# Gated last layer: top-32 taken on the logits in PSUM, sums gathered by TensorE, layer normalisation read from PSUM

## What was changed

The logits' bias is now added by TensorE, as a matmul of a matrix whose row 0 is ones with the bias. VectorE selects on the logits where they stand in PSUM. ScalarE takes an exponential of all logits, and a second one of what is left after the selection; GpSimd subtracts the two. The in-branch is scaled by its reciprocal sum inside the transposition, which becomes a matmul with a diagonal matrix. TensorE also adds the output bias, x and the out-branch into bank 7, and both the statistics and the normalisation read bank 7. VectorE's list for tile t is now: four rounds of t (reciprocal of the sums ahead of the last), statistics of t-1. The two trips become one pass of 32 tiles (TT = 32), x comes through a ring of three batches, and the gelu goes batch by batch. The diff, without declarations and most removed lines:

```diff
-PER_TRIP = 4
-TT = PER_TRIP * NT
+TT = B * NT
+RINGX = 3
+GONE = -3e38
...
+        row0 = sb("row0", [P, P])
+        x = sb("x", [P, RINGX, NT, D])
+        xT = sb("xT", [P, RINGX, NC, S])
+        eleft = sb("eleft", [P, 4, D])
+        top1 = sb("top1", [P, 4, 8])
+        fulls = sb("fulls", [P, 2, D])
+        mmean = sb("mmean", [P, 2])
+        drsum = sb("drsum", [P, 2, P])
...
+        def units(t):
+            return [(2 * t + br) % 4 for br in range(2)]
         with nc.Block() as block:
             @block.sync
             def _(sp):
+                def load(b):
+                    if b >= RINGX:
+                        sp.wait_ge(in_full, NT * (b - RINGX + 1))
+                        sp.wait_ge(xs_done, NT * (b - RINGX + 1))
+                    sp.dma_start(xT[:, b % RINGX, :, :], scr["x5T"][b].rearrange("(c p) n -> p c n", p=P))\
+                        .then_inc(loaded[b % RINGX], 16)
+                    sp.dma_start(x[:, b % RINGX, :, :], scr["x5"].rearrange("(b t p) n -> b p t n", p=P, t=NT)[b])\
+                        .then_inc(loaded[b % RINGX], 16)
                 for b in range(B):
                     sp.dma_start(conv[:, :, b, :], scr["xc"][b]).then_inc(conv_in[b], 16)
...
                 sp.dma_start(w_lin[:, :, :], A["w_lin"]).then_inc(setup_in, 16)
                 sp.dma_start(gamma[:, :], A["gamma"]).then_inc(setup_in, 16)
                 sp.dma_start(beta[:, :], A["beta"]).then_inc(setup_in, 16)
...
                     sp.dma_start(b_lin[:, br, :], A["b_lin"][br:br + 1, :].to_broadcast([P, D])).then_inc(setup_in, 16)
                 sp.dma_start(b_out[:, :], A["b_ffn1"].rearrange("(a n) -> a n", a=1).to_broadcast([P, D]))\
                     .then_inc(setup_in, 16)
...
+                sp.dma_start(w[:, :, :], A["w_ffn1"].rearrange("(c p) n -> p c n", p=P)).then_inc(setup_in, 16)
+                for b in range(RINGX):
+                    load(b)
+                rows = out.rearrange("b (t p) n -> b t p n", p=P)
+                for t in range(TT):
+                    if t % NT == 2 and t // NT + RINGX - 1 < B and t >= NT:
+                        load(t // NT + RINGX - 1)
+                    sp.wait_ge(ln_done, t + 1)
+                    sp.dma_start(rows[t // NT, t % NT], z[:, t % 2, :]).then_inc(stored[t % 2], 16)
+                for i in range(2):
+                    sp.wait_ge(stored[i], 16 * TT // 2)
+            @block.tensor
+            def _(pe):
+                def lin(t):
+                    b, q = t // NT, t % NT
+                    if q == 0:
+                        pe.wait_ge(gelu_done, 2 * b + 2)
+                    for br in range(2):
+                        if t >= 2:
+                            pe.wait_ge(exp_done, 2 * (t - 2) + br + 1)
+                        pe.matmul(bank[units(t)[br]], row0[:, :], b_lin[:, br, :], start=True, stop=False)
+                        pe.matmul(bank[units(t)[br]], conv[:, br, b, q * P:(q + 1) * P], w_lin[:, br, :],
+                                  start=False, stop=True).then_inc(lin_full, 1)
+                def full(t):
+                    if t >= 2:
+                        pe.wait_ge(fulls_done, t - 1)
+                    b, q = t // NT, t % NT
+                    pe.wait_ge(loaded[b % RINGX], 32 * (b // RINGX + 1))
+                    for c in range(NC):
+                        mm = pe.matmul(bank[4 + t % 2], xT[:, b % RINGX, c, q * P:(q + 1) * P], w[:, c, :],
+                                       start=(c == 0), stop=(c == NC - 1))
+                    mm.then_inc(full_full, 1)
+                def turn(t):
+                    pe.wait_ge(drsum_done, t + 1)
+                    pe.wait_ge(xs_done, t + 1)
+                    if t >= 1:
+                        pe.wait_ge(xsT_out, t)
+                    for c in range(NC):
+                        mm = pe.matmul(bank[6][:, c * P:(c + 1) * P], xs[:, t % 2, c * P:(c + 1) * P],
+                                       drsum[:, t % 2, :], start=True, stop=True)
+                    mm.then_inc(xsT_full, 1)
+                def total(t):
+                    if t >= 1:
+                        pe.wait_ge(ln_done, t)
+                    pe.matmul(bank[7], row0[:, :], b_out[:, :], start=True, stop=False)
+                    pe.matmul(bank[7], ident[:, :], x[:, (t // NT) % RINGX, t % NT, :], start=False, stop=False)
+                    pe.wait_ge(zo_done, t + 1)
+                    pe.matmul(bank[7], ident[:, :], zo[:, t % 2, :], start=False, stop=False)
+                    pe.wait_ge(xsT_out, t + 1)
+                    for c in range(NC):
+                        mm = pe.matmul(bank[7], xsT[:, t % 2, c, :], w[:, c, :], start=False, stop=(c == NC - 1))
+                    mm.then_inc(in_full, 1)
+                pe.wait_ge(setup_in, 16 * 7)
+                pe.wait_ge(row0_done, 2)
+                for t in range(2):
+                    lin(t)
+                    full(t)
+                for t in range(TT):
+                    if t + 2 < TT:
+                        lin(t + 2)
+                        full(t + 2)
+                    turn(t)
+                    total(t)
+            @block.scalar
+            def _(act):
+                act.wait_ge(bn_ready, 1)
+                for b in range(B):
+                    for br in range(2):
+                        act.activation(conv[:, br, b, :], conv[:, br, b, :], ACT.Gelu, scale=bscale[:, br:br + 1],
+                                       bias=bshift[:, br:br + 1]).then_inc(gelu_done, 1)
+                def exp_all(t):
+                    act.wait_ge(nmax_done, t + 1)
+                    if t >= 2:
+                        act.wait_ge(zo_done, t - 1)
+                        act.wait_ge(xs_done, t - 1)
+                        act.wait_ge(rsum_ready, t - 1)
+                    for br, u in enumerate(units(t)):
+                        act.wait_ge(first_done, 2 * t + br + 1)
+                        act.activation(expv[:, u, :], bank[u], ACT.Exp, bias=nmax[:, u:u + 1],
+                                       accum_out=esum[:, u:u + 1]).then_inc(exp_done, 1)
+                def take_full(t):
+                    act.wait_ge(rsum_ready, t + 1)
+                    act.wait_ge(full_full, t + 1)
+                    u = units(t)[0]
+                    act.activation(fulls[:, t % 2, :], bank[4 + t % 2], ACT.Copy, scale=rsum[:, u:u + 1]).then_inc(fulls_done, 1)
+                    if t >= 2:
+                        act.wait_ge(xsT_full, t - 1)
+                    act.activation(drsum[:, t % 2, :], ident[:, :], ACT.Copy, scale=rsum[:, u + 1:u + 2]).then_inc(drsum_done, 1)
+                def exp_left(t):
+                    if t >= 2:
+                        act.wait_ge(sel_done, t - 1)
+                    for br, u in enumerate(units(t)):
+                        act.wait_ge(top_done, 2 * t + br + 1)
+                        act.activation(eleft[:, u, :], left[:, u, :], ACT.Exp, bias=nmax[:, u:u + 1]).then_inc(eleft_done, 1)
+                def turned(t):
+                    act.wait_ge(xsT_full, t + 1)
+                    if t >= 2:
+                        act.wait_ge(in_full, t - 1)
+                    act.activation(xsT[:, t % 2, :, :], bank[6].rearrange("p (c q) -> p c q", q=P), ACT.Copy)\
+                        .then_inc(xsT_out, 1)
+                def normalise(t):
+                    act.wait_ge(nmean_done, t + 1)
+                    if t >= 2:
+                        act.wait_ge(stored[t % 2], 16 * (t // 2))
+                    act.activation(z[:, t % 2, :], bank[7], ACT.Identity, scale=rstd[:, t % 2:t % 2 + 1],
+                                   bias=nmean[:, t % 2:t % 2 + 1]).then_inc(ln_done, 1)
+                for t in range(TT + 2):
+                    if t < TT:
+                        exp_all(t)
+                    if t >= 2:
+                        normalise(t - 2)
+                    if t < TT:
+                        take_full(t)
+                    if 1 <= t <= TT:
+                        turned(t - 1)
+                    if t < TT:
+                        exp_left(t)
             @block.vector
             def _(dve):
                 link = chain_of(dve, bn_step)
+                dve.memset(row0[:, :], 0.0).then_inc(row0_done, 1)
+                dve.wait_ge(row0_done, 1)
+                dve.memset(row0[0:1, :], 1.0).then_inc(row0_done, 1)
                 for b in range(B):
                     dve.wait_ge(conv_in[b], 16)
                     for br in range(2):
...
                 link(dve.tensor_tensor(bshift[:, :], bmv[:, :, 0], bscale[:, :], ALU.mult))
                 dve.tensor_tensor(bshift[:, :], beta[:, :], bshift[:, :], ALU.subtract).then_inc(bn_ready, 1)
+                steps = [0]
+                def select_first(t):
+                    if t >= 2:
+                        dve.wait_ge(nmax_done, t - 1)
+                        dve.wait_ge(eleft_done, 2 * (t - 2) + 2)
+                    for br, u in enumerate(units(t)):
```

(142 more changed lines are left out.)

178 lines of the change are left out of this document (removed).

## The program it belongs to

```python
xc = einsum('ngf,gf->ng', x2d.reshape(n, g, 4), conv_w) + conv_b      # made by an earlier stage
xn = (xc - mean) * rsqrt(var + 1e-5) * gamma + beta                   # mean, var over all 4096 rows
logits = gelu(xn) @ lin_w.T + lin_b                                   # two branches: "so" (out), "si" (in)
s_out, i_out = top_k(softmax(logits_so), 32); s_in, i_in = top_k(softmax(logits_si), 32)
full = x @ weight
out_branch = full at i_out, times s_out, zero elsewhere
in_branch = (x at i_in, times s_in, zero elsewhere) @ weight
x = layernorm(x + out_branch + in_branch + bias)
```

## Baseline

| what | value |
|---|---|
| time, median of 3 runs | 5398.35 us (5391.53 to 5403.63) |
| profiled execution, span | 5422.3 us, taken beside the timed runs; no separate time is kept for it |
| first instruction of the gated stage on DVE / first logits tile on DVE | 4825.86 us / 4858.62 us |
| DVE ends trip one / begins trip two | 5128.7 us / 5143.4 us |
| granted TensorE clock, whole span | 0.909 of full |
| busy share of the whole span | PE 78%, DVE 59%, POOL 41%, ACT 39% |

### Its profile

One profiled execution on the slowest core, in us unless ns is written; L12 is line 12 of the kernel. 1 busy time (PEld: TensorE's weight loads), 2 busy tenths in 40 slices (PEclk: granted clock), 3 DMA queues, 4 the chain that ended last, 5 costly groups with the idle time before them and its releaser, 6 DMA issues. The chain is left out here.

```text
span 5422.3 us, 63777 instructions
## 1 busy us (share of the span) xinstructions
PE 4228.4 (78%) x19489; PEld 2564.7 (47%) x19489; DVE 3207.4 (59%) x7520; ACT 2089.9 (39%) x4560; POOL 2243.3 (41%) x1833
## 2 busy tenths in 40 slices
PE   5878778787787659999996877878778787747666
PEld 2444434444344348888885434444344443423222
DVE  6475574655747346666664545555455554549788
ACT  2332324324243235555553525445254452521111
POOL 1433334343243446666664425334153351523343
PEclk8988999899998879999998999989999899978777
DMA  2000000000000058887876212212112121130100
GB/s 78 9 27 17 26 27 8 27 13 30 27 8 27 9 157 231 231 230 224 228 227 168 70 52 50 70 28 78 54 49 71 28 77 54 40 130 14 55 37 19
DMA packets 247636, 406.86 MB, mean 75 GB/s; under 512 B 49755, under 2 KB 115483, under 8 KB 247427
## 3 DMA queue, kind: packets, MB, share of 16 engines
q1 hardware_dynamic: 209538, 332.95, 19.8%
q0 software_dynamic: 37888, 71.49, 5.9%
HBM read 255.13 MB, written 82.07 MB: 62 GB/s over the span
## 5 line engine op out<-in xcount | busy, mean ns | idle before, releaser
L1529 POOL TENSOR_TENSOR l_probs<-l_probs,l_rsum 128x1024 f32<-128x1024 f32 x256 | 484.5, 1895 | 366.6 <-DVE l_rsum L1482 364.6
L919 PE MATMUL moe_bank<-moe_rowsT_part,moe_gu_part 128*128 128x256 f32 x4608 | 572.3, 285 | 12.9 <-DVE moe_rowsT_part L1028 7.7
L919 PEld LDWEIGHTS moe_bank<-moe_rowsT_part,moe_gu_part 128*128 128x128 f32 x4608 | 562.5, 193 | 31.1 <-issue 29.8
L472 POOL TENSOR_TENSOR l_probs<-l_probs,l_rsum 128x256 f32<-128x256 f32 (+3 forms) x256 | 318.8, 1255 | 296.1 <-DVE l_rsum L427 296.1
L381 PE MATMUL l_bank<-l_kpad,l_qT 128*128 128x128 f32 (+3 forms) x1024 | 330.8, 453 | 139.1 <-PEq L742 139.1
L1475 DVE TENSOR_REDUCE l_nmax<-l_psum 128x2 f32<-128x1024 f32 x256 | 313.1, 1223 | 177.7 <-PE l_psum L1435 175.3
L1504 ACT ACTIVATE l_probs<-l_psum,l_nmax 128x512 f32<-128x512 f32 x512 | 347.7, 685 | 164.9 <-DVE l_nmax L1475 162.8
L447 ACT ACTIVATE l_probs<-l_probs,l_nmax 128x384 f32<-128x384 f32 (+3 forms) x512 | 282.8, 553 | 294.8 <-DVE l_nmax L420 294.8
L420 DVE CUSTOM_DVE_ANT_0 l_probs<-l_bank,l_bias 128x384 f32<-128x384 f32 (+3 forms) x512 | 230.8, 488 | 221.9 <-PE l_bank L381 221.7
L919 PE MATMUL moe_bank<-moe_dn_part,moe_hid_part 128*128 128x512 f32 x1152 | 283.6, 400 | 67.4 <-POOL moe_hid_part L1106 59.7
L1464 PE MATMUL l_psum<-cst_ident,l_probs 128*128 128x128 f32 x2048 | 296.8, 282 | 49.6 <-ACT l_pT L1514 41.6
(11 more groups left out here) (256 smaller groups left out, 8590.4 us busy)
## 6 DMA issues: line engine op xcount, KB each, us to landing
moe_w_gu<-in_w_gate SPq DMA_DIRECT2D x64, 768.0 KB, 10.6
moe_w_gu<-in_w_up SPq DMA_DIRECT2D x64, 768.0 KB, 12.3
moe_w_dn<-in_w_down SPq DMA_DIRECT2D x64, 768.0 KB, 6.7
l_q_stack<-l_q_high SPq DMA_DIRECT2D x256, 64.0 KB, 2.0
l_k_stack<-l_k_high SPq DMA_DIRECT2D x256, 64.0 KB, 2.0
l_k_stack<-l_k_low SPq DMA_DIRECT2D x256, 64.0 KB, 2.0
l_q_stack<-l_q_low SPq DMA_DIRECT2D x256, 64.0 KB, 2.0
scratch_rows<-l_x2w SPq DMA_DIRECT2D x8, 1152.0 KB, 4.7
```

Source lines behind the costliest of these rows:

```text
L472: pool.tensor_tensor(pr, pr, rsum[:, n % 4, :].rearrange("p (h a) -> p h a", a=1) .to_broadcast([P, 2, width(t)]), ALU.mult).then_inc(prob ...
L919: mm = pe.matmul(out, left(a).bitcast(F32R), right(b).bitcast(F32R), start=(first and k == 0), stop=(last and k == len(TERMS) - 1))
L1529: pool.tensor_tensor(pr, pr, rsum[:, n % DEEP, :].rearrange("p (h a) -> p h a", a=1) .to_broadcast([P, 2, S]), ALU.mult).then_inc(probs_re ...
```

## Expected

A loop through VectorE, GpSimd and TensorE was to bound: first selection at 4850, first tile 11 us, 31 periods of 16.4, tail 18, about 5388 against 5422; 34 us less, rounded to 28, giving 5370 us, range 5325 to 5418.

## Measured

Change in run time: -1.4%.

The changed kernel takes 5322.72 us (median of 4 runs, 5321.46 to 5324.43) against 5400.69 us before (4 runs): 78 us less, ratio 0.9857, 95% interval 0.9843 to 0.9871.

A forecast was written before the change was run, and what follows sets the result against it.

The forecast's parts named there:

- VectorE sets the pace before, at 15.7 us a tile: Gated stage before the change: VectorE is busy 55.93 of 60 us and a tile takes 15.7 us.
- Afterwards the period is a loop from VectorE through GpSimd and TensorE back to VectorE's statistics: Changed tile loop: VectorE starts tile t+2 only after reading t's statistics from bank 7, so it waits for TensorE.
- What VectorE could do alone: VectorE's own work after the change, with statistics: about 12.2 us per tile; if it alone bound, 108 us shorter.
- The loop takes 16.4 us: From the start of tile t+1, maxima through statistics and handoffs were counted as 16.4 us per tile.
- The three terms that no row had priced: Parts of the loop: negation 0.5 us, four small GpSimd operations 1.9 us, diagonal transposition 1.5 us.
- the first tile and the tail: Outside the 31 periods of the gated stage: first tile 11 us, tail 18 us.
- the 6 us by which the prediction rounded down: The whole gain was counted as 34 us, then lowered to 28 us for a longer period.
- TensorE's clock would be about 0.9, near 0.82 in the worst case: TensorE after the change: about 14 us of work per tile, 17 us at clock 0.82; about 0.9 expected with less idling.
- The ends give 33 us (boundary 25, first logits 8 earlier): Gain outside the steady tiles: some 25 us of idle and refill between trips goes, first logits about 8 us earlier.
- The prediction's two ways of counting: Whole gain: gains at the ends (25 and 8 us), or a sum from first selection to end, 34 us less.
- A way to a slower kernel by the clock, 5415 us: TensorE's clock stays near 0.82, the period becomes 18 us, ending near 5415 us; slower overall was given 0.20.

## Afterwards

### Why the prediction was right about the structure and wrong about the size

The kernel went from 5400.7 to 5322.7 us, 78 us faster; the forecast was 28 us faster, 5370, with a range of 5325 to 5418 that the result just misses. In the traces the gated stage, the only one that was changed, went from 600.4 to 527.2 us. No single cause gives most of the gain; the largest is that 32 tiles now go through in one pass instead of two trips. The parts, read from the traces:

- **One pass in place of two trips, 28 us in the traces.** Before, 43.6 us passed between the first selections of the last tile of trip one and the first of trip two, where a steady period is 15.7. With the drain, the cleared semaphores and the new fill put back between tiles 16 and 17, the changed kernel took 5357.95 us, 35 us longer.
- **A shorter steady period, 22 us.** It fell from 15.70 to 14.98 us, 31 times, since VectorE is no longer what a tile waits for. Two useless MAX8 per tile, 1.28 us, cost the kernel before 16 us (0.63 us in each steady period, the rest went into a wait) and the changed kernel nothing that can be told from its spread. VectorE's own list went from 15.0 to 11.05 us per tile: 2.9 us of work left it (the logits pass, the weighing and the joining, with the small operations beside them), and its four rounds take 1.05 us less, as they wait less for one another. It now waits 3.9 us per tile for TensorE.
- **An earlier first selection, 15 us.** Before, gelu over all batches (7.5 us), a table load and a copy of 3.6 us stood ahead of the first logits, and the logits pass and a first exponential ahead of the first selection. After, the gelu of the first batch suffices and the selection reads the logits directly.
- **GpSimd's additions ahead of each trip, 14 us.** Before, GpSimd added the output bias to 16 tiles of x before the first subtraction of a trip, and the first period took 22.0 and 23.5 us instead of 15.7. TensorE adds this bias now.

Against these stand about 5 us more at the end of the stage and 1 us in the odd periods at the start and the end of a pass. The earlier first selection and the end of GpSimd's additions were read from the traces only; no run undid either alone.

Point by point:

- *VectorE sets the pace before, at 15.7 us a tile.* Right for 26 of the 30 periods within the trips, as the two useless MAX8 show. In the first period of each trip it was GpSimd, which the prediction did not see.
- *Afterwards the period is a loop from VectorE through GpSimd and TensorE back to VectorE's statistics.* Right. Two small GpSimd operations more, 0.34 us of period, cost 11.5 us; one output-bias matmul of 0.86 us less, inside the loop, gained 27 us (5295.65). What VectorE could do alone was put at about 12.2 us a tile and measured 11.05; it is not reached, as VectorE waits 3.9 us per tile.
- *The loop takes 16.4 us.* **This is the step that failed: the terms of the loop were put too high.** It measured 14.98 us, and 31 times the difference is 44 us, nearly all of the 50 us by which the forecast was short. The terms, forecast against measured from start to start: maxima 1.4 and 1.38; negation 0.5 and 0.31; the four small GpSimd operations 1.9 and 1.40; subtraction 2.34 and 2.44; gating 1.27 and 1.37; transposition 1.5 and 0.96; three sums 2.6 and 2.58; weight matmuls 3.5 and 3.70; statistics 0.9 and 0.84; handoffs 0.5 and nothing apart, being in the others. The three terms that no row had priced (negation, small operations, transposition) carry 1.23 us of the 1.43. The only small GpSimd operation that the kernel before had in each tile was a power, which takes 0.55 us; a scale or an addition takes 0.22 us. Beyond the loop, the first tile and the tail were put at 29 us together and took 36; the 6 us by which the prediction rounded down and the 5 us between 73 us in the traces and 78 in the times make up for that.
- *TensorE's clock would be about 0.9, near 0.82 in the worst case.* Wrong by the granted clock: 1.00 through the whole steady stretch (0.96 with the start and the end of the stage). The kernel before left TensorE idle for 3.5 to 5.0 us per tile in one piece, and the eight matmul instructions of the product of x and the weight, which follow the transposes, took 4.7 to 6.2 us, where at full clock they take 3.6; afterwards one piece of 0.98 us is left. How close this was is shown by the kernel without the logits' bias matmuls: 1.7 us less work per tile, TensorE idle 2.7 us in one piece, clock 0.91, periods of 15.0 and, in 23 of 29 tiles, 16.65 us, 5360.55 us in all, so 38 us slower. The Trainium skill, "Perfetto Trace Analysis", section "Matmul Optimizations", says that the matmul engine scales its power with utilization, so that matmuls should run back to back; by that rule, less work on TensorE can cost time, and the trace of that kernel agrees, with a clock of 0.91 where it was 1.00.
- *The ends give 33 us (boundary 25, first logits 8 earlier).* Too small: the boundary was worth 28 us in the traces and 35 us when put back, the first logits came 10 us earlier and the first selection 14.7 us, and the 14 us of GpSimd's additions had no term. The prediction's two ways of counting also disagree: 33 us at the ends less 31 times 0.7 us for the longer period leaves 11 us, while its sum from the first selection to the end gave 34. The sum stood closer in part because it counted the new kernel's own times, in which GpSimd's additions do not occur.
- *A way to a slower kernel by the clock, 5415 us.* It did not come to pass, but the clock can do this: without the logits' bias matmuls, halved stretches made the kernel 38 us slower.

### What to carry to other kernels

Where engines hand a tile around in a circle, price the circle from start to start and not each engine's busy share: an operation of 0.2 us on a mostly idle engine costs in full if it stands in the circle, and 1.3 us on the busy engine cost nothing if that engine waits anyway. A chain of waits can name the wrong one: check the label against the neighbour's end. Before taking work off TensorE outside the circle, look at the longest piece of idle that this leaves and at the granted clock. Look at the first tile of a pass by itself: what an idle engine does ahead of its first handoff, here 16 additions, delays everyone. And a drain between two passes of a software pipeline cost about two tile periods here (28 us before, 35 us in the changed kernel), more than the shorter tile gained.

### What the runs showed of the hardware that I had not expected

- Less matmul work made the kernel slower. Over steady 60 us windows: with 0.98 us (changed kernel) and 1.30 us (two more GpSimd operations) of TensorE idle per tile, the granted clock was 1.00; with 2.68 us, 0.91; with 3.5 to 5.0 us in the kernel before, 0.82. The same idle of 2.7 us was followed by matmuls at full rate in 6 tiles of 29 and by a stretch at half in 23, so the loss comes and goes between tiles. A stretch at 1.2 GHz rather than 2.4 is plain in a pair of bias instructions, 1.91 us against 1.02.
- MAX8 and MATCH_REPLACE8 cost the same from PSUM as from SBUF: 690 against 678 ns, and 680 against 676 ns.
- Scaling inside the transposition is not free. The transposition with a diagonal matrix takes eight instructions for four blocks, where plain transposes take four. In the steady stretch after the change it took 0.96 us and the plain one before 0.91 us, but the first ran at a granted clock of 1.00 and the second mostly at 0.50. At 0.50 both can be seen, the plain one before (first two rows, 0.91 us to the next instruction) and the one with a diagonal matrix in the drain after the change (last two rows, 1.84 us):

```profile
5010.09 1.11 PE L2011 MATMUL gl_psum<-cst_ident,gl_xs 128*128 128x128 f32 x4 [4.84 <-POOL gl_xs L2149]
...
5011.00 5.48 PE L1995 MATMUL gl_psum<-gl_w,gl_xT 128*128 128x512 f32 x8
```

```profile
5290.65 2.05 PE L1980 MATMUL gl_psum<-gl_drsum,gl_xs 128*128 128x128 f32 x8 [7.83 <-issue]
5292.49 1.91 PE L1987 MATMUL gl_psum<-gl_b_out,gl_row 128*128 128x512 f32 x2
```

By that ratio plain transposes at full clock would take some 0.5 us less per tile, an estimate, inside the circle. The Trainium skill, "Perfetto Trace Analysis", section "Transposes", recommends transposes over standard matmuls for this, and these rows agree.
